# Setup work moved from VectorE to GpSimd, and attention weights loaded in four parts over two queues

## The chip, the cores and the metric

The kernel runs on one core of a Trainium2 chip. The metric is the device time of one execution in microseconds (us). Engines are named as the profile names them: PE is TensorE, PEld its weight load, DVE VectorE, ACT ScalarE, POOL GpSimd, SP SyncE; a q behind a name (SPq) is the engine's sequencer, which issues the DMAs.

## The reference

For 16 sequences of 128 rows by 256 columns, one gated cross-attention layer and one mixture-of-experts layer are computed, all in float32:

```python
x = x + tanh(g_xattn) * attention(layernorm(x), ctx, ctx, mask)   # 8 heads of 32, biases bq, bk, bv, bo
x = x + tanh(g_ffn) * experts(layernorm(x))                       # 8 experts, the best 2 of each row
# attention: softmax((q Wq + bq)(k Wk + bk) / sqrt(32), masked) (v Wv + bv) Wo + bo
# experts:   bids = sigmoid(x conf_w + conf_b) * wealth; softmax over the top 2 bids;
#            each expert: (silu(x gate) * (x up)) down, 256 -> 1024 -> 256
```

As the softmax sums to one, the kernel doesn't add bv to the values: it forms the product of bv and Wo once, adds bo, and puts the sum into the last matmul of the attention.

## The kernel before

The program has two stages. **Phase A** (`phase_a`) does the attention, the second norm, the choice of experts and the scatter of rows to the experts' regions in memory; **phase B** (`phase_b`) loops over the blocks of 128 rows of each expert and begins when every engine has finished phase A. Expert weights are split into a high and a low part; w_dn has two slots for the down weights, and slot 1 is zeroed in phase A.

Phase A is a software pipeline written out by hand. `STEPS` has 20 steps; in step k each engine works on row block k (one sequence), the rest of block k-1 and the second norm of block k-2, in the order of its own `step(k)`. An engine takes its instructions in order, so a wait holds all that stands behind it. For one block the chain is: `stats_1`, `moments_1` and `variances_1` (DVE, two blocks at a time), `rstd_1` (POOL), `norm_1` giving `xn` (DVE), its transpose (PE, L473), `xn_t` (ACT), `queries` (PE, L494), `queries_keys` giving `qk_t` (DVE), `scores` (PE, L510), `tops` giving the row maxima `ntop` (DVE, L644), `exponents` (ACT, L406), weight transposes (PE, L517), `attended` (PE), `attention_out` (PE) and `residual` (DVE). `masks` (PE, L502) puts the additive mask, made by POOL's `additive_mask`, under the scores, once the exponents of the block before are done.

The constants come by DMA. SP issues, in this order, x0, ctx0, `w_keys` (Wk and Wq side by side, 512 KB, its own semaphore keys_ld), `w_rest` (Wv, Wo and conf_w, 520 KB, counted on const_ld), mask 0, x1, ctx1, x2, x3 and on; ACT issues the small `b_cols` and the broadcast `vectors`, both counted on const_ld. PE waits for `w_keys` in step 0, does the keys of block 0, waits for all of const_ld, does the bias product bv Wo (L572, four matmuls) and then the values. DVE waits for const_ld ahead of `bqk_c` (L788), which stands before `norm_1(0)`; ACT waits for it ahead of its tanh, which stands before `values(0)`.

`biases` (DVE, from L790) adds bo to the product, and splits the 264 numbers into three bfloat16 parts, rounding and subtracting in turn; three multiplications with columns of the identity put the parts into rows 0 to 2 of `bias3`, which a matmul with ones adds up. A memset of w_dn's slot 1 (128x4096 float32, L806) follows. All of this stands in DVE's step 0 behind `tops(0)` and ahead of DVE's part of step 1. Its first user is `attention_out(0)` in step 1.

## Time and profile before

| what | us |
|---|---|
| median of 3 timed runs (587.1 to 587.76) | 587.2 |
| the profiled execution | 586.08 |
| its span in the trace | 584.3 |
| busy in the span: PE | 509.2 (87%) |
| DVE | 295.6 (51%) |
| ACT | 250.9 (43%) |
| POOL | 203.6 (35%) |

Phase A lasts until about 190 us of the span, phase B from there to its end. A matmul's end is modelled and matmuls are pipelined, so a group of matmuls is read from its start to the start of what follows. In the chain that ended last PE has 60% of the span; the longest pieces of that chain all lie behind 192 us.

### The profile page before, as it was taken

The page shows a single profiled execution, that of the slowest core. Times are in us where ns is not written, and L with a number is a line of the kernel's source. Part 1 is how long each engine was busy: PE and PEld are TensorE (multiplying, and loading weights), DVE is VectorE, ACT ScalarE, POOL GpSimd, SP SyncE. Part 2 cuts the span into 40 slices and gives each one's busy share as a digit, 9 for nine tenths or more (in the row PEclk, how much of TensorE's full clock was granted, in tenths as well). Part 3 has the DMA queues.
Part 4 walks back from the last instruction along what each step waited for, and adds up shares of the span by engine and source line. Part 5 has one row for each costly group of instructions (what it writes and reads, how often), then busy time and mean ns, then how long its engine had stood idle before and what let it go on. Part 6 is the DMA issues. An engine that isn't in the chain of part 4 may idle for free.

```text
span 584.3 us, 12035 instructions
## 1 busy us (share of the span) xinstructions
PE 509.2 (87%) x3223; PEld 418.8 (72%) x3224; DVE 295.6 (51%) x714; ACT 250.9 (43%) x660; POOL 203.6 (35%) x232
## 2 busy tenths in 40 slices
PE   4498898989950699989999999998999999999992
PEld 3377676767730477868888888887788888888871
DVE  1655877777742587683333333338533333333331
ACT  1346657576530576662323333327533333233230
POOL 3002355453335187392121221216832222121212
PEclk9789999999965699999999999999999999999996
DMA  8604122211112797771111211154311111111111
GB/s 294 237 29 137 48 90 94 71 38 47 47 55 82 213 313 249 234 243 27 27 27 27 27 27 27 27 174 114 99 27 28 27 27 27 27 27 27 29 25 18
DMA packets 26459, 49.86 MB, mean 85 GB/s; under 512 B 3264, under 2 KB 22848, under 8 KB 24384
## 3 DMA queue, kind: packets, MB, share of 16 engines
q1 hardware_dynamic: 17840, 32.57, 16.9%
q0 software_dynamic: 7296, 9.47, 9.6%
q10 hardware_dynamic: 1296, 7.48, 4.0%
q8 instruction: 13, 0.21, 0.2%
q14 instruction: 14, 0.11, 0.1%
HBM read 36.76 MB, written 12.75 MB: 85 GB/s over the span
## 4 chain that ended last, share of the span: by engine, by line
PE 60%; issue 2%; DVE 1%; DMA 1%; ACT 1%; POOL 0%; DVEq 0%; SPq 0%; POOLq 0%; ACTq 0%
PE ps_g L1018 19%; PE ps_u L1018 18%; PE ps_y L1034 11%; PE ps_t L1024 5%; PE ps_y L1033 5%; PE ps_x L1008 1%; PE ps_y L1036 1%; DVE meta L1164 1%; DMA out<-y_out,ids 1%; DVE x_lo L1166 1%; ACT x_hi L1092 1%; DMA xb<-expert_rows 0%; POOL out L1220 0%; POOL y_out L1236 0%; DVEq L1084 0%
## 5 line engine op out<-in xcount | busy, mean ns | idle before, releaser
L1171 DVE TENSOR_TENSOR act_s<-silu,ps_u 128x512 f32<-128x512 f32 x76 | 52.2, 687 | 176.5 <-ACT silu L1096 176.5
L1096 ACT ACTIVATE silu<-ps_g 128x512 f32<-128x512 f32 x76 | 45.4, 598 | 190.5 <-PE ps_u L1018 190.5
L1034 PE MATMUL ps_y<-w_dn,a_hi 128*128 (+1 forms) x312 | 117.3, 404 | 1.0 <-DVE y_ring L1182 1.0
L1235 POOL CAST ids<-meta 128x1 int32 x39 | 10.2, 261 | 200.6 <-DVE y_ring L1182 198.2
L1033 PE MATMUL ps_y<-w_dn,a_lo 128*128 (+1 forms) x273 | 79.6, 292 | 0.0
L1220 POOL DMA_INDIRECT out<-y_out,ids x40 | 64.6, 1615 | 30.7 <-POOL y_out L1236 30.4
L1018 PE MATMUL ps_g<-w_hi,x_hi 128*128 128x512 f32 x152 | 62.3, 410 | 8.0 <-DVE x_lo L1166 8.0
L1034 PEld LDWEIGHTS ps_y<-w_dn,a_hi 128*128 128x128 f32 x312 | 58.8, 189 | 9.7 <-DVE y_ring L1182 1.2
L1018 PE MATMUL ps_g<-w_hi,x_lo 128*128 128x512 f32 x152 | 60.9, 401 | 0.0
L1018 PE MATMUL ps_u<-w_hi,x_hi 128*128 128x512 f32 x152 | 60.7, 399 | 0.0
L1018 PE MATMUL ps_g<-w_lo,x_hi 128*128 128x512 f32 x152 | 60.5, 398 | 0.0
L1018 PE MATMUL ps_u<-w_lo,x_hi 128*128 128x512 f32 x152 | 60.3, 397 | 0.0
L1018 PE MATMUL ps_u<-w_hi,x_lo 128*128 128x512 f32 x152 | 60.0, 395 | 0.0
L1033 PEld LDWEIGHTS ps_y<-w_dn,a_lo 128*128 128x128 f32 x273 | 51.4, 188 | 1.8
L1175 DVE TENSOR_TENSOR a_lo<-ps_t,a_hi 128x512 fp32r<-128x512 f32 x77 | 52.5, 681 | 0.1
L406 ACT ACTIVATE pr<-ps_s,ntop 128x128 f32<-128x128 f32 x128 | 45.1, 378 | 14.8 <-DVE ntop L644 14.8
L116 POOL TENSOR_TENSOR w_dn<-raw,w_dn 128x1024 fp32r<-128x1024 f32 x16 | 42.8, 2682 | 22.4 <-ACT w_dn L112 22.4
L1100 ACT ACTIVATE a_hi<-ps_t 128x512 fp32r<-128x512 f32 x77 | 46.2, 600 | 0.0
L1024 PE MATMUL ps_t<-ident,act_s 128*128 128x128 f32 x308 | 46.1, 272 | 0.0
L338 POOL TENSOR_TENSOR rstd<-mv,minus_half 128x1 f32<-128x1 f32 x16 | 9.0, 563 | 93.3 <-DVE mv L681 93.3
L1024 PEld LDWEIGHTS ps_t<-ident,act_s 128*128 128x128 f32 x308 | 37.3, 141 | 5.2
L1018 PEld LDWEIGHTS ps_g<-w_hi,x_hi 128*128 128x128 f32 x152 | 28.9, 190 | 16.6 <-DVE x_lo L1166 10.7
(156 smaller groups left out, 943.7 us busy)
## 6 DMA issues: line engine op xcount, KB each, us to landing
raw<-in_w_experts SPq DMA_DIRECT2D x8, 2048.0 KB, 8.7
raw<-in_w_experts ACTq DMA_DIRECT2D x7, 1024.0 KB, 5.3
xb<-expert_rows SPq DMA_DIRECT2D x39, 129.0 KB, 2.1
x_all<-in_x SPq DMA_DIRECT2D x16, 128.0 KB, 2.2
ctx_s<-in_ctx_t SPq DMA_DIRECT2D x16, 128.0 KB, 2.1
out<-x SPq DMA_DIRECT2D x16, 128.0 KB, 1.7
expert_rows<-pad_rows SPq DMA_DIRECT2D x8, 129.0 KB, 2.7
mask_s<-in_mask SPq DMA_DIRECT2D x8, 128.0 KB, 2.3
```

Of the source, the lines that this page charges most:

```text
L116: eng.tensor_tensor(lo, src, hi.bitcast(F32), ALU.subtract).then_inc(done, 1)
L406: ins = act.activation(pr[:, b % 2, h, :], ps_s[:, j, m * S:(m + 1) * S], ACT.Exp, bias=ntop[:, b % 2, h:h + 1], accum_out=rsum[:, b % 2, ...
L1018: ins = pe.matmul(bank[:, :], x_part[:, kk, :], w_part[:, at:at + CH], start=(i == 0), stop=(i == len(passes) - 1))
L1024: ins = pe.transpose(ps_t[c][:, n * P:(n + 1) * P], act_s[c][:, n * P:(n + 1) * P], ident[:, :])
L1033: pe.matmul(ps_y2[:, 0:DM], a_lo[c][:, n, :], w[:, 0:DM], start=False, stop=False)
L1034: ins = pe.matmul(ps_y2[:, :], a_hi[c][:, n, :], w, start=(k == 0), stop=(k == KI - 1))
L1096: act.activation(silu[c][:, :], ps_g[c][:, :], ACT.Silu).then_inc(silu_ok, 1)
L1100: act.activation(a_hi[c][:, :, :].rearrange("p k s -> p (k s)"), ps_t[c][:, :], ACT.Copy).then_inc(a_hi_ok, 1)
L1171: dve.tensor_tensor(act_s[c][:, :], silu[c][:, :], ps_u[c][:, :], ALU.mult).then_inc(act_ok, 1)
L1175: dve.tensor_tensor(a_lo[c][:, :, :].rearrange("p k s -> p (k s)"), ps_t[c][:, :], a_hi[c][:, :, :].rearrange("p k s -> p (k s)").bitcast( ...
L1220: pool.indirect_dma_start(out[:, :], bass.IndirectOffsetOnAxis(ap=ids[:, 0:1].bitcast(U32), axis=0), y_out[:, :], None, compute_op=ALU.add ...
L1235: pool.tensor_copy(ids[:, :], meta[:, bass.ds(at(), 1), 1:2].rearrange("p a b -> p (a b)")).then_inc(ids_ok, 1)
```

## The change

- DVE keeps the sum of product and bo and one small copy. The split runs on POOL (`biases` there, four instructions, behind `additive_mask(0)` and the constants of POOL, ahead of POOL's step 0). The third part is no longer rounded on its own.
- The three parts are no longer put in place by multiplications: DVE copies one row of each into rows 0, 32 and 64 of `bias3` (`bias_rows`, in step 1 between `sums_wide(0)` and `queries_keys(1)`); POOL has zeroed `bias3` before.
- POOL zeroes w_dn's slot 1 behind its own constants, ahead of `rstd_1(0)`.
- `w_keys` and `w_rest` are loaded in four parts. SP issues Wk, x0, x1, Wv, mask 0, Wo with conf_w, ctx1, x2, x3 and on; ACT issues ctx0, Wq, `b_cols` and `vectors`. Each part of the first three has its own semaphore, for which keys, values and queries of block 0 wait.
- On PE the bias product moves from between keys and values of step 0 to the end of step 0, behind the scores, with its wait for const_ld.

```diff
--- before.py
+++ after.py
@@ -161,7 +161,7 @@
     wealth_s, gates = vectors_s[:, NB:NB + E], vectors_s[:, NB + E:NB + E + 2]
     tanh_g = sb("tanh_g", [P, 2])
     bias_f, bias_r = sb("bias_f", [P, NB]), sb("bias_r", [P, NB])
-    bias_p = [sb(f"bias_p{j}", [P, NB], BF16) for j in range(3)]
+    bias_p = [sb(f"bias_p{j}", [P, NB], BF16) for j in range(2)]
     bias_w = sb("bias_w", [P, NB])
     bias3 = sb("bias3", [P, NB], BF16)
 
@@ -203,7 +203,8 @@
     ps_slot = bank7[:, 0:2 * E]
 
     const_ld, const_pool, const_dve, const_act = sem("const_ld"), sem("const_pool"), sem("const_dve"), sem("const_act")
-    keys_ld, pad_st, bias_ps = sem("keys_ld"), sem("pad_st"), sem("bias_ps")
+    wk_ld, wq_ld, wv_ld, pad_st, bias_ps, bias_ok = (sem(n) for n in (
+        "wk_ld", "wq_ld", "wv_ld", "pad_st", "bias_ps", "bias_ok"))
     x_ld, ctx_ld = ([sem(f"{n}{p}") for p in range(LD_RING)] for n in ("x_ld", "ctx_ld"))
     mask_ld = [sem(f"mask_ld{p}") for p in range(2)]
     x1_st = [sem(f"x1_st{p}") for p in range(X1_RING)]
@@ -256,12 +257,13 @@
             sp.dma_start(mask_s[:, q % 2, :, :], mask[2 * q:2 * q + 2, :, :].rearrange("b p s -> p b s"))\
               .then_inc(mask_ld[q % 2], 16)
 
+        w_keys, w_rest = (g[n].rearrange("(k p) n -> p k n", p=P) for n in ("w_keys", "w_rest"))
+        sp.dma_start(wk_s, w_keys[:, :, 0:DM]).then_inc(wk_ld, 16)
         load_x(0)
-        load_ctx(0)
-        sp.dma_start(w_keys_s[:, :, :], g["w_keys"].rearrange("(k p) n -> p k n", p=P)).then_inc(keys_ld, 16)
-        sp.dma_start(w_rest_s[:, :, :], g["w_rest"].rearrange("(k p) n -> p k n", p=P)).then_inc(const_ld, 16)
+        load_x(1)
+        sp.dma_start(wv_s, w_rest[:, :, 0:DM]).then_inc(wv_ld, 16)
         load_mask(0)
-        load_x(1)
+        sp.dma_start(w_rest_s[:, :, DM:2 * DM + E], w_rest[:, :, DM:2 * DM + E]).then_inc(const_ld, 16)
         load_ctx(1)
         load_x(2)
         load_x(3)
@@ -317,6 +319,16 @@
         pool.tensor_copy(token[:, :], token_i[:, :]).then_inc(const_pool, 1)
         pool.wait_ge(const_pool, 11)
         pool.tensor_copy(ident_b[:, :], ident[:, :]).then_inc(const_pool, 1)
+        pool.memset(bias3[:, :], 0.0).then_inc(bias_ok, 1)
+        pool.memset(w_dn[:, 1, :, :, :].bitcast(F32), 0.0).then_inc(dn_split, 1)
+
+        def biases():
+            c = Chain(pool, bias_ok, 2)
+            pool.wait_ge(bias_ok, 2)
+            c.done(pool.tensor_copy(bias_p[0][:, :], bias_f[:, :]))
+            c.done(pool.tensor_tensor(bias_r[:, :], bias_f[:, :], bias_p[0][:, :], ALU.subtract))
+            c.done(pool.tensor_copy(bias_p[1][:, :], bias_r[:, :]))
+            c.done(pool.tensor_tensor(bias_w[:, :], bias_r[:, :], bias_p[1][:, :], ALU.subtract))
 
         def additive_mask(q):
 
@@ -363,6 +375,7 @@
         pool.tensor_scalar(pad_id[:, :], token[:, 0:1], float(T), None, ALU.add).then_inc(const_pool, 1)
         pool.tensor_scalar(run[:, 0, :], iota_e[:, :], float(REGION // P), None, ALU.mult).then_inc(const_pool, 1)
         pool.wait_ge(const_pool, 15)
+        biases()
 
         def step(k):
             if is_row(k - 1):
@@ -385,6 +398,8 @@
 
     @block.scalar
     def _(act):
+        act.dma_start(ctx_s[:, 0, :, :], ctx_t[0, :, :, :]).then_inc(ctx_ld[0], 16)
+        act.dma_start(wq_s, g["w_keys"].rearrange("(k p) n -> p k n", p=P)[:, :, DM:2 * DM]).then_inc(wq_ld, 16)
         act.dma_start(b_cols[:, :], g["b_heads"]).then_inc(const_ld, 16)
         act.dma_start(vectors_s[:, :], g["vectors"].partition_broadcast(P)).then_inc(const_ld, 16)
 
@@ -475,6 +490,8 @@
 
         def keys(b):
             pe.wait_ge(ctx_ld[b % LD_RING], 16 * (b // LD_RING + 1))
+            if b == 0:
+                pe.wait_ge(wk_ld, 16)
             after(pe, qk_ok, b)
             for m in range(KD):
                 for kk in range(KD):
@@ -482,6 +499,8 @@
                               start=(kk == 0), stop=(kk == KD - 1))
 
         def values(b):
+            if b == 0:
+                pe.wait_ge(wv_ld, 16)
             for kk in range(KD):
                 ins = pe.matmul(ps_v, ctx_s[:, b % LD_RING, kk, :], wv_s[:, kk, :], start=(kk == 0), stop=(kk == KD - 1))
             ins.then_inc(v_ps, 1)
@@ -489,6 +508,8 @@
         def queries(b):
             pe.wait_ge(xnt_ok, b + 1)
             pe.wait_ge(v_ok, b + 1)
+            if b == 0:
+                pe.wait_ge(wq_ld, 16)
             for m in range(KD):
                 for kk in range(KD):
                     ins = pe.matmul(ps_qk[:, m, :], wq_s[:, kk, m * P:(m + 1) * P], xn_t[:, b % 2, kk, :],
@@ -540,7 +561,7 @@
         def attention_out(b):
             pe.wait_ge(att_ok, b + 1)
             if b == 0:
-                pe.wait_ge(const_dve, 3)
+                pe.wait_ge(bias_ok, 9)
             pe.matmul(ps_y, ones[:, :], bias3[:, 0:DM], start=True, stop=False)
             for kk in range(KD):
                 ins = pe.matmul(ps_y, att_t[:, kk, :], wo_s[:, kk, :], start=False, stop=(kk == KD - 1))
@@ -562,16 +583,8 @@
             ins.then_inc(z_ps, 1)
 
         def step(k):
-            if k == 0:
-                pe.wait_ge(keys_ld, 16)
             if is_row(k):
                 keys(k)
-                if k == 0:
-                    pe.wait_ge(const_ld, 16 * N_CONST)
-                    for kk in range(KD):
-                        ins = pe.matmul(ps_y, b_cols[:, 2 * KD + kk:2 * KD + kk + 1].to_broadcast([P, P]),
-                                        wo_s[:, kk, :], start=(kk == 0), stop=(kk == KD - 1))
-                    ins.then_inc(bias_ps, 1)
                 values(k)
             if is_row(k - 1):
                 pe.wait_ge(exp_ok, 2 * k - 1)
@@ -603,12 +616,18 @@
                 scores(k)
             if is_row(k - 2):
                 confidence(k - 2)
+            if k == 0:
+                pe.wait_ge(const_ld, 16 * N_CONST)
+                for kk in range(KD):
+                    ins = pe.matmul(ps_y, b_cols[:, 2 * KD + kk:2 * KD + kk + 1].to_broadcast([P, P]),
+                                    wo_s[:, kk, :], start=(kk == 0), stop=(kk == KD - 1))
+                ins.then_inc(bias_ps, 1)
             if is_row(k - 1):
                 attention_out(k - 1)
 
         for k in STEPS:
             step(k)
-        pe.wait_ge(dve_end, 10)
+        pe.wait_ge(dve_end, 1)
         pe.matmul(ps_slot[:, 0:E], ones[:, :], run[:, 0, :], start=True, stop=True).then_inc(counts_ps, 1)
 
     @block.vector
@@ -788,23 +807,17 @@
         dve.tensor_scalar(bqk_c[:, :], b_cols[:, 0:2 * KD], ROOT, None, ALU.mult).then_inc(const_dve, 1)
 
         def biases():
-
-            c = Chain(dve, dve_end, 0)
             dve.wait_ge(bias_ps, 1)
-            dve.wait_ge(const_pool, 15)
-            c.mark(dve.tensor_tensor(bias_f[:, 0:DM], ps_y, vectors_s[:, 0:DM], ALU.add))
-            c.done(dve.tensor_copy(bias_f[:, DM:NB], vectors_s[:, DM:NB]))
-            c.done(dve.tensor_copy(bias_p[0][:, :], bias_f[:, :]))
-            c.done(dve.tensor_tensor(bias_r[:, :], bias_f[:, :], bias_p[0][:, :], ALU.subtract))
-            c.done(dve.tensor_copy(bias_p[1][:, :], bias_r[:, :]))
-            c.done(dve.tensor_tensor(bias_f[:, :], bias_r[:, :], bias_p[1][:, :], ALU.subtract))
-            c.done(dve.tensor_copy(bias_p[2][:, :], bias_f[:, :]))
-            c.done(dve.tensor_scalar(bias_w[:, :], bias_p[0][:, :], ident[:, 0:1], None, ALU.mult))
-            c.done(dve.scalar_tensor_tensor(bias_w[:, :], bias_p[1][:, :], ident[:, 1:2], bias_w[:, :], ALU.mult, ALU.add))
-            dve.scalar_tensor_tensor(bias3[:, :], bias_p[2][:, :], ident[:, 2:3], bias_w[:, :], ALU.mult, ALU.add)\
-               .then_inc(const_dve, 1)
-            dve.memset(w_dn[:, 1, :, :, :].bitcast(F32), 0.0).then_inc(dn_split, 1)
-            dve.sem_inc(const_dve, 1)
+            dve.wait_ge(bias_ok, 1)
+            dve.tensor_tensor(bias_f[:, 0:DM], ps_y, vectors_s[:, 0:DM], ALU.add).then_inc(const_dve, 1)
+            dve.tensor_copy(bias_f[:, DM:NB], vectors_s[:, DM:NB]).then_inc(const_dve, 1)
+            dve.wait_ge(const_dve, 3)
+            dve.sem_inc(bias_ok, 1)
+
+        def bias_rows():
+            dve.wait_ge(bias_ok, 6)
+            for j, part in enumerate((bias_p[0], bias_p[1], bias_w)):
+                dve.tensor_copy(bias3[32 * j:32 * j + 1, :], part[32 * j:32 * j + 1, :]).then_inc(bias_ok, 1)
 
         def step(k):
             front = choose(front_pair(k)) if front_pair(k) is not None else 9 * (lambda: None,)
@@ -824,6 +837,8 @@
             back[3]()
             if is_row(k - 1):
                 sums_wide(k - 1)
+            if k == 1:
+                bias_rows()
             if is_row(k):
                 if k == 0:
                     dve.wait_ge(const_dve, 1)
@@ -863,7 +878,7 @@
 
         for k in STEPS:
             step(k)
-        base = 9
+        base = 0
         dve.wait_ge(weigh, WEIGH * NP)
         dve.sem_inc(dve_end, 1)
         chain = Chain(dve, dve_end, base + 1)
```

## Rows read from the trace of the kernel before

**Rows 1.** the page: busy tenths of TensorE in 40 slices of the span

```profile
PE   4498898989950699989999999998999999999992
```

**Rows 2.** timeline, steps 1 and 2: start, length, instruction, [idle before, releaser], us

```profile
21.33 0.61 PE L502 MATMUL ps_s<-mask_b,ident_b 128*128 128x256 bf16 x4 [0.75 <-ACT pr L406]
...
22.92 3.47 DVE L806 MEMSET w_dn<- 128x4096 f32 x1 [0.80 <-issue]
...
26.81 0.38 DVE L633 TENSOR_SCALAR xn<-x_all,mv,rstd 128x256 f32<-128x256 f32 x1
...
27.25 0.69 PE L473 MATMUL bank<-ident,xn 128*128 128x128 f32 x2 [5.31 <-DVE xn L633]
...
28.58 1.91 PE L494 MATMUL bank<-xn_t,w_keys_s 128*128 128x128 f32 x8
...
32.95 1.22 DVE L644 TENSOR_REDUCE ntop<-ps_s 128x8 f32<-128x1024 f32 x1 [0.45 <-PE ps_s L510]
...
39.83 0.69 DVE L639 SCALAR_TENSOR_TENSOR qk_t<-bank,bqk_c 128x512 f32<-128x512 f32 x1 [1.99 <-PE bank L494]
...
41.37 1.23 DVE L644 TENSOR_REDUCE ntop<-ps_s 128x8 f32<-128x1024 f32 x1 [0.22 <-PE ps_s L510]
```

**Rows 3.** windows: stretch, busy of the five engines, granted clock, DMA share, GB/s

```profile
27.00:32.00 5.00, 4.75 (x36) 3.99 (x36) 1.29 (x4) 1.37 (x3) 0.00 (x0) 0.50 0.04 13
```

**Rows 4.** timeline, the first, third and last of VectorE's ten bias operations

```profile
18.25 0.41 DVE L795 TENSOR_TENSOR bias_f<-bank,vectors_s 128x256 f32<-128x256 f32 x1
...
18.77 0.30 DVE L797 CAST bias_p<-bias_f 128x264 bf16<-128x264 f32 x1
...
21.62 0.49 DVE L804 SCALAR_TENSOR_TENSOR bias<-bias_p,ident,bias_w 128x264 bf16<-128x264 bf16 x1
```

**Rows 5.** timeline, step 0

```profile
7.91 2.05 PE L481 MATMUL bank<-ctx_s,w_keys_s 128*128 128x128 f32 x8 [7.91 <-DMA w_keys_s<-in_w_keys]
...
9.75 1.91 PE L572 MATMUL bank<-w_rest_s,b_cols 128*128 128x256 f32 x4
...
11.45 1.31 PE L486 MATMUL bank<-w_rest_s,ctx_s 128*128 128x256 f32 x4
...
11.71 0.61 DVE L633 TENSOR_SCALAR xn<-x_all,mv,rstd 128x256 f32<-128x256 f32 x1 [0.79 <-POOL rstd L334]
...
11.76 1.10 POOL L325 TENSOR_SCALAR mask_b<-mask_s 128x256 bf16<-128x256 int32 x1
...
14.29 1.16 PE L494 MATMUL bank<-xn_t,w_keys_s 128*128 128x128 f32 x8 [0.47 <-ACT xn_t L393]
...
17.10 1.23 DVE L644 TENSOR_REDUCE ntop<-ps_s 128x8 f32<-128x1024 f32 x1 [0.85 <-PE ps_s L510]
```

**Rows 6.** timeline of SP, the issues of w_rest and of x1

```profile
2.22 0.47 SPq L262 DMA_DIRECT2D w_rest_s<-in_w_rest  x1
...
3.25 0.75 SPq L247 DMA_DIRECT2D x_all<-in_x  x1
```

**Rows 7.** DMA issues: queue, count, KB each, us to landing; the same two

```profile
w_rest_s<-in_w_rest SPq DMA_DIRECT2D x1, 520.0 KB, 7.1
...
x_all<-in_x SPq DMA_DIRECT2D x1, 128.0 KB, 6.7
```

**Rows 8.** list of waits, 46 to 160 us: waiter, waited for, total us, times, longest

```profile
POOL rows L344 <- DMA expert_rows<-rows,pos: 0.5, 1, 0.5
```

**Rows 9.** groups of GpSimd by shape: count, busy us, mean ns, idle before

```profile
L303 POOL MEMSET ident<- 128x128 f32 x1 | 0.2, 204 | 0.3 <-POOLq L1294 0.3
...
L304 POOL MEMSET pad_rows<- 128x258 f32 x1 | 0.3, 315 | 0.0
...
L1236 POOL COPY y_out<-y_ring 128x256 f32 x39 | 18.6, 477 | 0.0
...
L116 POOL TENSOR_TENSOR w_dn<-raw,w_dn 128x1024 fp32r<-128x1024 f32 x16 | 42.8, 2682 | 22.4 <-ACT w_dn L112 22.4
...
L334 POOL TENSOR_TENSOR rstd<-mv,minus_half 128x2 f32<-128x2 f32 x8 | 5.8, 729 | 7.7 <-DVE mv L627 7.7
```

## The prediction, made before the result was known

> **What bounds the kernel now.** I read the page's slices first. After about 190 us PE is nearly full and nothing of the change is there, but in the first two slices of 14.6 us it is busy four tenths of the time [rows 1]. So I went to the timeline of the first 45 us and asked of each gap which wait ended last in it.
>
> The large gap is between step 0 and step 1. `tops(0)` starts at 17.10 and ends at 18.33. VectorE then runs the ten operations of `biases`, back to back from 18.25 to 22.11, and the memset of w_dn, 3.47 us from 22.92 to 26.39; only then comes the normalisation of row 1 (26.81). PE has finished the masks of step 1 at 21.94 and stands until 27.25: its transpose waited 5.31 us for `xn`. While it stands, the granted clock falls to 0.50, the lower of its two levels, and the eight query matmuls after the gap take 1.91 us where step 0 paid 1.16 [rows 2 to 5]. From the end of `tops(0)` to the start of `tops(1)` (32.95) the kernel needs 14.62 us; from the end of `tops(1)` (34.17) to `tops(2)` (41.37) it needs 7.20, and step 2 carries more work. VectorE is thus the bound of this one stretch by its order, not by its load.
>
> The second gap is the start. PE begins at 7.91, released by w_keys; w_rest, issued at 2.22, lands 7.1 us later at 9.32; row x1, issued at 3.25, lands 6.7 later at 9.95. PE then does the keys (2.05), the bias product (1.91 for four matmuls) and the values, which end at 12.76; `xn` of row 0 ends at 12.32. The bias product and half of w_rest sit ahead of work that needs neither [rows 5 to 7].
>
> After step 1 the list of waits from 46 to 160 us has one DMA in it, 0.5 us on GpSimd [rows 8]. The steps follow each other, and phase B starts when phase A ends, so I let a shift at step 1 pass to the end undiminished.
>
> **The change part by part.** *The step-1 stretch.* Eight of VectorE's ten bias operations and the memset leave it; what stays after `tops(0)` are the sum and the small copy, about 0.55 us (18.25 to 18.77, the start of the next) [rows 4]. Then come stats and moments of row 2 and `xn(1)`, some 1.2 us, done about 1.9 us after `tops(0)`, well ahead of the exponentials (3 us in step 1: PE's masks start at 21.33). So step 1 should run like step 2: 14.62 - 7.20 = **7.4 us** less, if the new wait is covered.
>
> The new wait is `bias_rows`, on VectorE in front of `queries_keys(1)`; queued behind it are that instruction, `attended(0)` and `tops(1)`, and PE's scores wait for the first. In step 2 `queries_keys` starts 5.66 us after the previous `tops` ends (39.83 - 34.17); this is the deadline. GpSimd starts its four operations at +0.55, or at up to +1.2 if the bias product, which PE now does behind the scores, takes 1.91 again, 0.7 more than `tops(0)` beside it. The trace has no such operation. A cast is priced by the nearest copy, 0.48 for 256 columns; a subtraction by line 116, 2.68 for 1024 columns, so 0.69 for 264, of which I make 0.8 for a fixed part [rows 9]. Two of each are 2.6, four semaphore hops 0.4 to 1.2: 3.4 in the middle, ending at about +4.0. Three one-row copies on VectorE cost at most 0.30 each (the 264-column cast): +4.9, inside the deadline by 0.8. Bounds: at zero it gains nothing more; at the price of the mask conversion (1.10 for 256 columns [rows 5]) four operations are 4.5, and the end is +7.2, 1.5 us late. Behind the chain on GpSimd wait `additive_mask(1)` (first needed in step 2) and, through it, SP's third later mask load, the second expert load and the store of row 0's result; all have several us.
>
> The trace shows that the two engines disturb each other: `xn(0)` took 0.61 us beside GpSimd's mask conversion, `xn(1)` 0.38 without it [rows 2, 5]. At 0.23 for each of three or four VectorE operations that is under 1 us, and it hits work with slack. The Trainium skill, *Advanced Engine Details and Errata* (VectorE Performance Modes), says that two-port VectorE instructions and GpSimd ones interfere or block each other, which speaks against moving this work to GpSimd. Were GpSimd held for all the 1.5 us or so of VectorE work in this window, the chain would end about 0.7 us late and the sum would be 7.7 instead of 8.4; the 0.23 above is milder.
>
> *The memset on GpSimd.* 128 columns took 0.20 and 258 took 0.32, so 0.85 ns a column and 3.6 us for 4096 [rows 9], from about 3.6 to 7.2. Behind it wait `rstd_1(0)` and the first mask; they need x1, not before about 8.2 (below), so it is covered. At the price of a subtraction (2.6 ns a column) it would last 10.7, to 14.3, and `xn(0)` would end some 3.3 us later than now. I take 3.6: the same kind of operation.
>
> *The loads.* Ahead of `wv` stand now Wk, x0, x1 and itself on SP, 768 KB, and up to 524 KB on ScalarE's queue: 1292 KB, against 1428 KB for w_rest. The two loads after w_rest, 256 KB, landed in 0.63 us (9.32 to 9.95), 0.32 for 128 KB, so `wv` lands near 9.0. By its place in the order (fourth issue, 2.22 + 7.1) it is 9.3; if the second queue cost nothing, 7.7. The last constant, Wo with conf, has 1684 KB ahead: 10.0; by its place (sixth, as x1) also 10.0. That is 0.6 later than now, and VectorE's `bqk_c` and ScalarE's tanh wait for it. x1 with 1024 KB is at 8.3 [rows 6, 7]. Wk, by the same rule with 512 KB ahead, lands at 7.0 or sooner; nothing ends on it, as the 2.05 us of keys are then done when `wv` lands. Runs of 1 KB instead of 2 KB cost little, as the rate just used is that of x1 and the mask, whose runs are no longer than that.
>
> So PE: the bias product, four matmuls of the values' shape, ran from the landing of w_rest at 9.32 to 11.66, in 2.34 us; values that start at 9.0 at that price end at 11.4, against 12.76: 1.4 earlier. `xn(0)`: 10.0 + 0.16 + 0.61 = 10.8, masks at about 11.0, both in time. If PE's clock rises later for having stood between keys and values, the queries cost up to 0.75 more [rows 2, 5]. I take **1.0 us**, with -0.5 and 2.3 as ends. The Trainium skill, *DMA: Bandwidth & Descriptors* (Issuing engines are not separate DMA queues), says that a second issuing engine only saves the time to issue. By it the order of the parts alone would pay; taking nothing at all for the loads leaves 7.4. An issue does take 0.47 us in the timeline, and my sum counts both queues' bytes.
>
> *Nothing else.* One bias tile less, other semaphores and PE's last wait cost nothing: the same instructions follow. SP keeps its count less one, so the first expert load comes some 0.5 earlier.
>
> **Sum.** 7.4 + 1.0 = 8.4 us off the profiled execution's 586.08 (span 584.3 plus 1.8): 577.7. That execution was 1.1 below the median of the three timed runs, 587.2, to which I refer: **578.8**.
>
> **The rivals.** (a) The loads gain nothing: Wo and `wv` land together near 10 or later, as x1 now does. For it: the last constant stands behind more bytes. Against it: PE no longer does 1.91 us of bias product there. Gain 7.0, 580.2.
> (b) PE stays at the lower level through steps 0 and 1, as keys and values are torn apart: queries +0.75, scores and transposes +0.5, and bias product, keys and values of step 1, some 1.7 us longer, push the weight transposes and the masks 1.3 past the exponentials. For it: the granted clock at 0.50 for the 5 us after the gap [rows 3]. Against it: PE then works without a pause. Gain 7.4 - 1.3 - 0.2 = 5.9, 581.3.
> (c) GpSimd's chain takes the place of the memset: with f32 and bf16 operands mixed, which no row has, it takes 7 us and `bias_rows` ends at +8.5. Gain 5.5, 581.7.
> (d) It doesn't do what it says: the stretch was cover for something later. Against it: PE's own wait names `xn`. 587.2.
> (e) Slower: the same chain at the price of line 334, where a GpSimd operation costs 0.73 us for two columns [rows 9]. From +14.1 on (four operations of 3 us each) `bias_rows` holds `tops(1)` longer than the memset did; at 5 us each it is +22, some 8 us late: 595. Against it: that row raises to a power, line 116 subtracts.
>
> **How the numbers follow.** Forecast 0.55, (a) 0.18, (b) 0.13, (c) 0.07, (d) 0.04, (e) 0.03. The range goes from 576.3, the loads at 2.3 with the profiled run's scatter, to 582.3, past (c). A measurement can tell 0.2% (1.2 us): faster 0.93, the same 0.04, slower 0.03.
>
> **What would show it.** In the new profile: no wait of PE over 1 us for `xn` in step 1; granted clock 1.00 from 22 to 33; `tops(1)` 7.2 to 7.5 us after `tops(0)`; GpSimd's four operations between 0.4 and 0.9 each; the values ending near 11.5 and `tops(0)` starting near 16. The prediction is wrong if VectorE's idle time before `qk_t` in step 1 is released by GpSimd, or if later steps have grown by what the first two lost.

## The result and the profile after

The changed kernel takes 577.25 us in the median of four runs (577.21 to 578.85), the kernel before 587.15 beside it (four runs, 586.2 to 587.76): a ratio of 0.9842, 95% interval 0.9816 to 0.9868 (the pairs in brackets behind later ratios are such intervals too). The forecast was 578.8, its range 576.3 to 582.3. The profiled execution took 577.27, its span 575.5; that of before 586.08 and 584.3. So the two profiles lie 8.8 us apart and the medians 9.9; the 1.1 between is the distance of before's profiled execution from its median.

PE's busy slices and its granted clock, from the page of the kernel after:

```profile
PE   4898989889720999899999999998999999999992
...
PEclk9999999999975899999999999999999999999997
```

The second slice has gone from four tenths to eight, the first has not moved [rows 1]. The pause between steps 0 and 1 is gone, much of the one at the start is left. The clock's dip (7, 5, 8) lies around 160 to 190 us, where phase A ends.

The timeline after, step 0 and step 1 (start, duration, engine, line, operation, idle time before and its releaser):

```profile
3.44 3.51 POOL L323 MEMSET w_dn<- 128x4096 f32 x1
...
9.52 2.08 PE L505 MATMUL bank<-w_rest_s,ctx_s 128*128 128x256 f32 x4 [3.14 <-DMA w_rest_s<-in_w_rest]
...
13.35 1.56 PE L515 MATMUL bank<-xn_t,w_keys_s 128*128 128x128 f32 x8 [0.47 <-ACT xn_t L408]
...
16.57 1.23 DVE L663 TENSOR_REDUCE ntop<-ps_s 128x8 f32<-128x1024 f32 x1 [0.85 <-PE ps_s L531]
...
18.40 0.40 POOL L328 CAST bias_p<-bias_f 128x264 bf16<-128x264 f32 x1 [5.58 <-DVEq L815]
...
18.89 0.69 POOL L329 TENSOR_TENSOR bias_r<-bias_f,bias_p 128x264 f32<-128x264 f32 x1
...
18.99 0.74 DVE L652 TENSOR_SCALAR xn<-x_all,mv,rstd 128x256 f32<-128x256 f32 x1
...
20.12 0.68 POOL L331 TENSOR_TENSOR bias_w<-bias_r,bias_p 128x264 f32<-128x264 f32 x1
...
21.85 0.37 DVE L820 CAST bias<-bias_w 1x264 bf16<-1x264 f32 x1
...
22.24 1.16 PE L515 MATMUL bank<-xn_t,w_keys_s 128*128 128x128 f32 x8
...
23.44 0.69 DVE L658 SCALAR_TENSOR_TENSOR qk_t<-bank,bqk_c 128x512 f32<-128x512 f32 x1 [1.22 <-PE bank L515]
...
24.98 1.22 DVE L663 TENSOR_REDUCE ntop<-ps_s 128x8 f32<-128x1024 f32 x1 [0.22 <-PE ps_s L531]
```

`tops(1)` starts 7.18 us after `tops(0)` has ended (17.80), where it was 14.62 [rows 2]. `xn(1)` is done at 19.73, and PE, which waited 5.31 for it [rows 2], does not wait. The last of GpSimd's four operations ends at 20.80, the last row copy on VectorE at 22.22, and `queries_keys(1)` starts at 23.44, released by PE. The granted clock is 1.00 in all of the first 45 us. In before it stood at 0.50 for ten of them, twice what [rows 3] show; a window of before:

```profile
22.30:32.40 10.10, 5.15 (x40) 4.39 (x44) 5.66 (x8) 1.37 (x3) 0.00 (x0) 0.50 0.46 187
```

To see where the 8.8 us come from, the profiles are cut at five marks: `tops(0)`, `tops(1)` and `tops(15)` start, phase B issues its first load (`xb`), the span ends. The table has all kernels of this study, one profile each; "to xb", from `tops(15)` to phase B's first load, is called the tail below. "Fall" is how long after the start of `tops(15)` the granted clock goes from 1.00 to 0.50, read in windows of 0.1 us (the expectations of e6 quote coarser readings).

| kernel | tops(0) | to tops(1) | to tops(15) | to xb | to the end | span | fall |
|---|---|---|---|---|---|---|---|
| before | 17.10 | 15.85 | 126.50 | 32.62 | 392.23 | 584.3 | 6.2 |
| after | 16.57 | 8.41 | 126.34 | 31.06 | 393.12 | 575.5 | 13.1 |
| e1_old_loads | 17.19 | 8.41 | 126.42 | 33.65 | 392.53 | 578.2 | 3.9 |
| e2_vector_setup | 16.85 | 15.67 | 126.53 | 32.75 | 392.20 | 584.0 | 5.9 |
| e3_memset_back | 16.83 | 12.15 | 126.42 | 30.77 | 393.33 | 579.5 | 13.1 |
| e4_bias_back | 16.09 | 9.56 | 126.50 | 33.16 | 392.99 | 578.3 | 4.7 |
| e5_vectors_last | 13.68 | 8.41 | 126.41 | 32.97 | 393.23 | 574.7 | 4.9 |
| e6_shift_1 | 16.06 | 8.42 | 127.31 | 33.64 | 393.67 | 579.1 | 4.2 |
| e7_shift_2 | 17.32 | 8.42 | 129.86 | 33.20 | 392.20 | 581.0 | 3.0 |
| e8_start | 15.58 | 8.41 | 126.33 | 33.00 | 393.38 | 576.7 | 5.3 |
| e9_after_again | 16.65 | 8.41 | 126.38 | 31.18 | 393.28 | 575.9 | 13.1 |
| e10_vectors_again | 13.40 | 8.42 | 126.38 | 32.30 | 392.60 | 573.1 | 7.1 |
| e11_fill_tail | 15.80 | 9.25 | 126.41 | 30.91 | 392.73 | 575.1 | 34.9 |
| e12_one_queue | 16.15 | 9.29 | 126.34 | 33.78 | 392.84 | 578.4 | 4.3 |

From before to after: 0.53 at the start, 7.44 in the stretch, 0.16 in steps 1 to 15, 1.56 in the end of phase A, and 0.89 lost in phase B; the sum is 8.8. The last two terms had no place in the forecast. These are the windows of after around them (us from:to, length, then PE, PEld, DVE, ACT and POOL busy, granted clock, DMA share, GB/s):

```profile
150.00:164.00 14.00, 7.57 (x84) 5.23 (x83) 8.67 (x37) 5.91 (x25) 5.26 (x6) 1.00 0.16 56
...
164.50:169.00 4.50, 0.66 (x6) 0.47 (x5) 3.20 (x25) 0.38 (x2) 2.72 (x3) 0.50 0.16 59
...
187.00:191.00 4.00, 4.00 (x11) 3.03 (x11) 2.36 (x2) 1.80 (x2) 0.00 (x0) 0.50 0.91 340
```

PE is half idle in these last steps of phase A, its clock falls in them, and phase B begins at 0.50. After keeps 1.00 until 13.1 us behind `tops(15)`, before until 6.2. The first load of phase B, in the timeline of after:

```profile
182.38 0.36 SPq L985 DMA_DIRECT2D xb<-expert_rows  x1
```

### The profile page after: what moved, and what is told of

Same layout as the page of the kernel before. It is cut to its first block, busy times and chain, and to the rows that moved or that the text cites. A ratio compares the mean times of both kernels' runs of the same rounds, so it can differ in the third digit from the quotient of the medians.

```text
span 575.5 us, 12038 instructions
## 1 busy us (share of the span) xinstructions
PE 506.7 (88%) x3223; PEld 416.4 (72%) x3224; DVE 290.3 (50%) x708; ACT 250.7 (44%) x660; POOL 209.2 (36%) x238
## 4 chain that ended last, share of the span: by engine, by line
PE 61%; issue 2%; DVE 1%; DMA 1%; ACT 1%; POOL 0%; DVEq 0%; SPq 0%; POOLq 0%; ACTq 0%
PE ps_g L1033 19%; PE ps_u L1033 19%; PE ps_y L1049 11%; PE ps_t L1039 5%; PE ps_y L1048 5%; PE ps_x L1023 1%; PE ps_y L1051 1%; DMA out<-y_out,ids 1%; DVE meta L1179 1%; DVE x_lo L1181 1%; ACT x_hi L1107 1%; DMA xb<-expert_rows 0%; POOL out L1235 0%; POOL y_out L1251 0%; DVEq L1099 0%
## 5 line engine op out<-in xcount | busy, mean ns | idle before, releaser
L116 DVE TENSOR_TENSOR w_lo<-raw,w_hi 128x1024 fp32r<-128x1024 f32 x28 | 34.3, 1266 | 7.2 <-ACT w_hi L112 7.0
```

The costliest lines, as they stand in the source:

```text
L116: eng.tensor_tensor(lo, src, hi.bitcast(F32), ALU.subtract).then_inc(done, 1)
```

## The experiments

**Which half of the change pays.** e1 keeps the GpSimd work and loads the weights as before; e2 keeps the loads and gives VectorE all of its ten operations and the memset back.

```
e1: - act.dma_start(ctx_s[:, 0, :, :], ...)    # and Wq: off ScalarE's queue
    + load_ctx(0)                              # SP: x0, ctx0, Wk+Wq whole, w_rest whole, mask0, x1
    - pe.wait_ge(wv_ld, 16)
    + pe.wait_ge(const_ld, 16 * N_CONST)
e2: - pool.memset(w_dn[:, 1, ...], 0.0)        # and biases() on GpSimd, bias_rows() on VectorE
    + c.done(dve.tensor_copy(bias_p[0], bias_f))   # the ten operations of before
    + dve.memset(w_dn[:, 1, ...], 0.0)
```

> The changed kernel with the loads of before: SP issues x0, ctx0, the whole of w_keys, the whole of w_rest, mask 0, x1; ScalarE only the two small ones; the bias product stays behind the scores. Theory (the 0.53 us that tops(0) came earlier is the bias product gone from in front of the values, not the loads): w_rest lands at 9.3, values end near 11.6, x1 at 9.95 makes xn(0) end near 12.3, tops(0) starts at 16.6 to 16.8, time 577.3 to 578. Rival (the loads in four parts are what moved the start): tops(0) back to 17.1 or later, 577.8 to 579. The stretch from tops(0) to tops(1) is 7.2 us in both.

> The changed kernel with the whole bias split and the memset of w_dn back on VectorE between tops(0) and step 1, the loads in four parts and the late bias product kept. Theory (the gain is the stretch between tops(0) and tops(1)): the stretch is 14.5 us again, PE waits some 5 us for xn(1) and its granted clock falls to 0.50, time 584.5 to 586. Rival (half the gain or more comes from loads and start): 581 or less.

e2 took 585.92 us, a ratio to before of 0.9995 (0.9975 to 1.0014). Its stretch is 15.67. The timeline of e2, PE's transpose of row 1:

```profile
27.00 0.69 PE L476 MATMUL bank<-ident,xn 128*128 128x128 f32 x2 [5.32 <-DVE xn L640]
```

The old wait is back to 0.01 us, the clock falls to 0.50 again (25.0 to 31.9), and with it goes the whole gain: the new loads and the late product alone are worth nothing that the times show.

e1 took 582.13, ratio 0.9921 (0.9896 to 0.9946), above the ranges of both theory and rival: it keeps the stretch, 8.41 as after's, but in the medians only 4.7 of the 9.9 us. Its `tops(0)` starts at 17.19, which is before's, though the bias product no longer stands in front of it. The timeline of e1, step 0:

```profile
13.09 0.60 PE L517 MATMUL ps_s<-mask_b,ident_b 128*128 128x256 bf16 x4 [1.24 <-POOL mask_b L335]
...
17.19 1.23 DVE L657 TENSOR_REDUCE ntop<-ps_s 128x8 f32<-128x1024 f32 x1 [0.85 <-PE ps_s L525]
```

PE waits 1.24 us for the mask: GpSimd converts it (11.84 to 12.94) behind `rstd`, and `rstd` needs row x1, which in the old order is loaded last. So the product moved out of the way bought nothing alone, against my theory. That the start's half microsecond belongs to the loads is likely and not shown. In the seven profiles with the new loads and after's step 0 (after, e2, e3, e4, e6, e7 and e9) `tops(0)` starts between 16.06 and 17.32, 16.62 in the mean, where the two with the old loads have 17.10 and 17.19. In each of the seven it starts 5.5 us, plus the time of the queries, behind the start of the values; the values start between 9.27 (e4) and 10.00 (e7), and the same eight query matmuls take from 1.16 (e6) to 1.98 us (e3). Of the 4.9 us between e1 and after in the medians the start is 0.6, and the end of phase A 2.6 (33.65 for 31.06); phase B gives 0.6 back, and e1's profiled execution lay 2.2 under its median. A window of e1 and its first load of phase B show the earlier fall and the later mark:

```profile
156.00:169.00 13.00, 7.98 (x43) 5.71 (x43) 5.70 (x33) 2.76 (x10) 4.78 (x6) 0.50 0.14 51
```

```profile
185.67 0.36 SPq L979 DMA_DIRECT2D xb<-expert_rows  x1
```

**Which piece of the stretch.** e3 puts only the memset back on VectorE, e4 only the bias operations.

```
e3: - pool.memset(w_dn[:, 1, :, :, :].bitcast(F32), 0.0).then_inc(dn_split, 1)
    + dve.memset(w_dn[:, 1, :, :, :].bitcast(F32), 0.0).then_inc(dn_split, 1)   # behind the bias sum
e4: - biases()        # on GpSimd
    - bias_rows()     # on VectorE
    + c.done(dve.tensor_copy(bias_p[0][:, :], bias_f[:, :]))   # and seven more on VectorE
```

> The changed kernel with the memset of w_dn alone back on VectorE, behind the two bias operations that stayed there. Theory (one queue of VectorE work with 1.6 us of slack: xn(1) was done at 19.73 and PE came to it at 21.36): 3.5 to 4.2 us more on VectorE make xn(1) 1.9 to 2.6 us late, tops(1) later by that, time 579.2 to 580. Rival (the clock makes the price: any pause of PE of a few us drops it to 0.50): 4 us and more, 581.5 or above, granted clock 0.50 in some of 22 to 30 us.

> The changed kernel with the ten bias operations back on VectorE, the memset left on GpSimd. Theory (1.6 us of slack): eight operations, 3.4 us, come back, xn(1) is 1.7 us late, time 578.9 to 579.5; with the memset alone (the kernel next to this one) the two losses add up to about 4, not to the 7.4 that both cost together, because each alone has the slack to itself and PE's clock stays up. Rival (the losses of the two parts simply add up to 7.4): 580.5 or above.

e3 took 583.36 (0.9942, 0.9923 to 0.9962), e4 580.86 (0.9905, 0.9880 to 0.9929). The stretch grows by 3.74 in e3 and by 1.15 in e4. The timeline of e3:

```profile
23.84 0.44 PE L487 MATMUL bank<-ident,xn 128*128 128x128 f32 x2 [2.17 <-DVE xn L651]
...
24.75 1.71 PE L514 MATMUL bank<-xn_t,w_keys_s 128*128 128x128 f32 x8
```

one window of it:

```profile
25.50:28.50 3.00, 3.00 (x35) 2.25 (x38) 1.12 (x2) 0.39 (x1) 0.00 (x0) 0.50 1.01 431
```

and the timeline of e4:

```profile
22.01 0.44 PE L477 MATMUL bank<-ident,xn 128*128 128x128 f32 x2 [1.09 <-DVE xn L641]
...
22.92 1.16 PE L504 MATMUL bank<-xn_t,w_keys_s 128*128 128x128 f32 x8
```

In e4 PE stands 1.09 us and the stretch costs 1.15: the pause is the price, and the queries still take 1.16. In e3 it stands 2.17, the granted clock falls to 0.50 behind the pause, the queries take 1.71, and the stretch costs 3.74, so 1.6 more than the pause. My theory priced the memset at its pause alone; the rival, that the clock adds to it, is what e3 shows. The two single costs make 4.9, both together 7.26 (15.67 less 8.41). The pauses alone make 3.26, together 5.32: in after `xn(1)` is done at 19.73 and PE comes to it at 21.36, and each move back by itself has these 1.6 us of slack, both together have them once, which explains the difference to within 0.4 and is what I expected for e4. The clock comes on top, at 0.50 for none of e4, 3.4 us of e3 and 6.8 of e2: beyond the pause the stretch costs 0.1, 1.6 and 1.9. The time of e4, 580.86, lies in the rival's range all the same; in the profiles it is the tail that puts it there (33.16 for 31.06).

**Why the loads gave 0.5 and not 1.0.** `wv` landed 7.2 us after its issue, at 9.5, though no more than 1.3 MB, itself counted, were issued ahead of it. The load of `vectors`, one row of 1.1 KB copied to 128 partitions, was on ScalarE's queue at that time. e5 issues it last on SP; e8 also reorders step 0 around the earlier data; e10 is e5 again; e12 takes e5 and puts every part on SP.

```
e5: - act.dma_start(vectors_s[:, :], ...partition_broadcast(P))
    + sp.dma_start(vectors_s[:, :], ...partition_broadcast(P))    # behind Wo
e8: e5, and b_cols with a semaphore of its own; in step 0 the transposes of xn
    ahead of the values, the masks behind the queries, tanh behind xn_t;
    the memset on GpSimd behind the first mask
e12: e5, and - act.dma_start(...)  + sp.dma_start(...)  for ctx0 and Wq
```

> The changed kernel with one DMA moved: the broadcast of vectors (137 KB) is issued by SP behind Wo instead of by ScalarE behind b_cols. Theory (while that broadcast is under way, 5.5 to 8.5 us in the changed kernel's profile, all DMA together moves 100 to 280 GB/s instead of 370, so it is what makes wv land at 9.5): wv lands near 6.2, values follow the keys at once, the last constant still lands near 10, and tops(0) starts 1.0 to 1.8 us earlier, 14.8 to 15.6. Rival (wv waits for its place in line, whatever is beside it): wv lands at 9 or later, tops(0) stays within 0.4 of 16.6.

> The changed kernel with its start rearranged: vectors behind Wo on SP; b_cols on a semaphore of its own, so that xn(0) and bqk_c wait for it and not for Wo; in step 0 PE turns xn ahead of the values and does the masks behind the queries, ScalarE copies xn_t before the values and does its tanh behind them; GpSimd zeroes w_dn behind the first mask. Theory (the start is bound by wv, and then by Wo through the one semaphore for all constants): queries start near 9.5 instead of 13.35, tops(0) at 12.5 to 14.0 instead of 16.57, time 2.5 to 4 us under the changed kernel's but for the clock's 1.5. Rival (something else, the mask or the first variance, binds the start): tops(0) at 15.5 or later.

> The kernel with the broadcast of vectors behind Wo, once more, on one chip with the changed kernel: tops(0) came 2.9 us earlier with it. Theory: its median lies 2 to 3.5 us under that of the changed kernel run beside it, as both have the same spread of the clock. Rival (the end of phase A gives it back, as its span of 574.7 against 575.5 could suggest): within 1 us.

> The kernel with vectors behind Wo, and all parts on SP: Wk, ctx0, x0, x1, Wq, Wv, mask 0, Wo, vectors; ScalarE issues b_cols only. Theory (both queues share the DMA engines; the second one only spares SP two issues of 0.45 us ahead of wv): wv lands 0.5 to 1.0 us later, tops(0) at 13.9 to 14.8 instead of 13.7, time within 1.2 us. Rival (two queues move more bytes at once): wv at 8 us or later, tops(0) at 15 or later.

The DMA issues of after (what, queue, count, KB, us to landing):

```profile
w_rest_s<-in_w_rest SPq DMA_DIRECT2D x1, 256.0 KB, 7.2
vectors_s<-in_vectors ACTq DMA_DIRECT2D x1, 137.0 KB, 6.2
```

and of e5:

```profile
w_rest_s<-in_w_rest SPq DMA_DIRECT2D x1, 256.0 KB, 4.2
```

The sixth microsecond in the windows of after:

```profile
5.00:6.00 1.00, 1.00 (x7) 1.00 (x6) 0.58 (x3) 0.00 (x0) 1.00 (x1) 1.00 0.44 121
```

and of e5:

```profile
5.00:6.00 1.00, 1.00 (x7) 1.00 (x6) 0.61 (x2) 0.00 (x0) 1.00 (x1) 1.00 1.06 340
```

The timeline of e5, values, queries and `tops(0)`:

```profile
6.62 2.07 PE L505 MATMUL bank<-w_rest_s,ctx_s 128*128 128x256 f32 x4 [0.23 <-DMA w_rest_s<-in_w_rest]
...
10.87 1.16 PE L515 MATMUL bank<-xn_t,w_keys_s 128*128 128x128 f32 x8 [0.47 <-ACT xn_t L408]
...
13.68 1.23 DVE L663 TENSOR_REDUCE ntop<-ps_s 128x8 f32<-128x1024 f32 x1 [0.85 <-PE ps_s L531]
```

With the broadcast among the first loads the DMA engines moved 121 GB/s in the sixth microsecond, with it behind them 340; `wv` lands in 4.2 us instead of 7.2, and `tops(0)` starts 2.9 us earlier (13.40 in e10). The place of the broadcast was the cause, as expected, the size well above the 1.0 to 1.8 I had written. e5 changes its order and its queue at once, and how it slows the loads beside it no run here shows. The times do not show a gain: e5 took 576.71 (0.9836, 0.9820 to 0.9852), but e10, the same kernel, 579.25 (574.88 to 579.9; 0.9879, 0.9865 to 0.9893), where the kernel after, repeated beside it as e9, took 578.0 (577.63 to 581.98; 0.9866, 0.9844 to 0.9887). So e10 lies 1.25 over e9 instead of 2 to 3.5 under it, and its own executions spread over 5 us, more than the start is worth.

> The changed kernel as it is, once more, beside the other three. Theory (where PE's clock falls at the end of phase A differs from one execution to the next): the runs spread over 577 to 580, wider than the 577.2 seen so far, and if the fall comes 3 to 6 us behind tops(15) in the profiled one the way from there to phase B is 32.5 to 33.7 instead of 31.1. Rival (577.2 is this kernel's own time): median within 0.3 of 577.2.

e9 spread as its theory said, with one execution at 581.98, and its median lies 0.8 from 577.2, outside the rival's 0.3. Its profiled execution had the late fall again (13.1), with a tail of 31.18.

e8 took 578.03 (0.9846, 0.9829 to 0.9862), and `tops(0)` started at 15.58 where I expected 12.5 to 14.0. Its timeline:

```profile
8.45 0.69 PE L491 MATMUL bank<-ident,xn 128*128 128x128 f32 x2 [2.06 <-DVE xn L661]
...
11.37 2.05 PE L518 MATMUL bank<-xn_t,w_keys_s 128*128 128x128 f32 x8 [0.52 <-issue]
...
14.28 1.24 PE L534 MATMUL ps_s<-qk_t 32*128 32x128 f32 x16
```

The reordering made PE stand 2.06 us for `xn` before the values, and then every matmul of step 0 ran at the slow price: queries 2.05 and scores 1.24, where e5 paid 1.16 and 0.73. The waits went, the price took them back. The rival had named 15.5 or later, but for another reason, a mask or a variance that binds the start.

e12 took 579.92 (0.9874, 0.9854 to 0.9894), the same as e10. Its values, in the timeline:

```profile
7.66 2.08 PE L505 MATMUL bank<-w_rest_s,ctx_s 128*128 128x256 f32 x4 [1.22 <-DMA w_rest_s<-in_w_rest]
```

They start at 7.66 on the landing of `wv`, e5's at 6.62, e10's at 6.99, and those of e11 below, which has e5's loads, at 7.25: the second queue brings the data about 0.4 to 1.0 us earlier. The Trainium skill, *DMA: Bandwidth & Descriptors* (Issuing engines are not separate DMA queues), says that issuing from several engines saves the issue time alone; two issues of 0.45 to 0.50 us left the SP queue's way in e5, and about as much or less was gained, so the trace agrees. What that is worth at `tops(0)` this pair doesn't tell: it starts at 16.15 and not at the 13.9 to 14.8 expected, but e12's queries ran at the slow price (2.08) and e10's took 1.16.

**Does a shift pass to the end?** The tail of phase A differs by up to 3 us between kernels with the same instructions in it. e6 and e7 shift it on purpose, with a useless memset of 1400 or 2800 columns on VectorE ahead of `tops(3)`.

```
+ if k == 3:
+     dve.wait_ge(dn_split, 1)
+     dve.memset(w_dn[:, 1, ...][:, 0:1400], 0.0).then_inc(shift_ok, 1)   # e7: 0:2800
```

> The changed kernel with a second, useless memset of 1400 columns on VectorE in step 3, ahead of tops(3): everything behind it comes some 1.0 to 1.2 us later and nothing else changes. Theory (when PE's granted clock falls at the end of phase A and rises at the start of phase B doesn't move along with the kernel's stages; the later it falls behind tops(15), the shorter the way from there to phase B: 31.1 us with the fall 12.8 us behind, 33.7 with 3.5): tops(15) is 1.0 to 1.2 later, but the way from tops(15) to the first load of phase B differs from 31.06 by 0.5 to 2.6 us, by where the fall comes. Rival (the stages carry the clock with them): that way stays 31.1 within 0.2 and the span is 576.5 to 576.8.

> The same with 2800 columns, 2.2 to 2.4 us later. Theory: again the way from tops(15) to phase B lies between 30.7 and 33.7 and goes by the place of the fall, longer where it falls sooner behind tops(15); from there to the end 392.2 to 393.4, longer where the clock rises later. Rival: 31.1 and 393.1, both within 0.2, span 577.7 to 578.0.

e6 took 580.28 (0.9888, 0.9872 to 0.9905), e7 580.92 (0.9889, 0.9866 to 0.9912), 3.0 and 3.7 us over after's 577.25, and 2.3 and 2.9 over the 578.0 of its repeat, with whose ratio the intervals overlap. The shift itself is 1.0 in e6 and 3.5 in e7 (127.31 and 129.86 against 126.34; the longer one made two steps late, more than I had allowed). The tail is 33.64 and 33.20 instead of 31.06, the clock falling 4.2 and 3.0 us behind `tops(15)` instead of 13.1. So in the profiles an addition of 1.0 us came with 3.6 more of span (579.1 for 575.5). That it was the shift which moved the fall is not shown, since kernels without one have the early fall too (table). The rival, that the stages carry the clock with them and the tail stays within 0.2 of 31.1, fits neither profile; phase B took 393.67 and 392.20.

That the fall makes the length of the tail, all fourteen profiles show together. From `tops(15)` to PE's last matmul of phase A, the counts, it is 17.5 to 17.7 us in the four where the clock falls late (after, e3, e9, e11) and 19.4 to 20.4 in the ten others, the more the sooner it falls (19.41 in e10, 20.40 in e7); from that matmul to `xb` it is 12.8 to 13.6 in all of them. The last `attention_out` alone takes 1.03 us in the four and 1.91 in the ten. The timeline of after:

```profile
159.49 1.03 PE L567 MATMUL bank<-w_rest_s,att_t 128*128 128x256 f32 x4
```

and of e10, where the clock had fallen at 155.4:

```profile
156.80 1.91 PE L567 MATMUL bank<-w_rest_s,att_t 128*128 128x256 f32 x4
```

e11 therefore holds the clock: it is e5 with 163 useless matmuls (161 in the expectation) into an idle bank where PE stands in the last steps of phase A and behind its last matmul, and 14 useless transposes ahead of phase B.

```
+ def fill(n):
+     for _ in range(n):
+         pe.matmul(bank4[:, DM:2 * DM], ones[:, :], mask_b[:, 1, ...], start=True, stop=True, ...)
+ fill(100)     # behind the counts; 63 more ahead of them, in three of the last steps and behind these
```

> The same with idle PE filled: in the last steps of phase A, behind its last matmul, and at the start of phase B, useless matmuls (161 of 256 columns, 14 turns of the identity) stand where PE would wait; what they write is never read. Theory (the time from tops(15) to the end varies with PE's granted clock alone): the clock stays at 1.00 from 150 to 195 us or falls late, the way from tops(15) to phase B is 30.5 us or less, from there to the end 390.5 to 391.5 instead of 392.2 to 393.4, and the median lies 2.5 to 4 us under the kernel without them, with less spread. Rival (useless matmuls in front of real ones cost what the clock gives): no gain, or slower by up to 2 us.

It took 575.14 (572.19 to 576.88), ratio 0.9785 (0.9761 to 0.9808): below the kernels run beside it (e9, e10, e12), with an interval that touches none of theirs, 2.9 us under the repeated after and 4.1 under e10, its own base. The spread did not become smaller, against the theory: 4.7 us, where e10 has 5.0. Windows of e11:

```profile
170.00:180.00 10.00, 10.00 (x92) 8.76 (x90) 0.16 (x2) 0.00 (x0) 4.50 (x5) 1.00 0.27 92
...
186.00:190.00 4.00, 3.65 (x9) 2.92 (x10) 2.62 (x3) 2.00 (x2) 0.00 (x0) 0.57 0.78 264
```

and its queries of step 0 in the timeline:

```profile
11.56 2.07 PE L515 MATMUL bank<-xn_t,w_keys_s 128*128 128x128 f32 x8 [0.47 <-ACT xn_t L408]
```

The clock stays at 1.00 through the end of phase A, where after and e5 stand at 0.50 in the same ten microseconds. The tail takes 30.91 (expected 30.5 or less); but the clock falls at 186.4, just as phase B sets in, and phase B takes 392.73, not the 390.5 to 391.5 expected. That this fall is the reason is not shown: e2, with the clock at 0.50 when phase B sets in, took 392.20. The profile thus shows the clock held and some 1.4 to 2.1 us of tail gained (32.30 and 32.97 in e10 and e5); the rest of the 4.1 it does not place. Its span is even 2.0 longer than e10's, which was the fastest of its five executions and did the queries of step 0 at the fast price; e11's profiled execution was the slowest of its five and began `tops(0)` 2.4 later.

## Why the prediction was right, and where it was not

**The stretch, 7.4: right, and by its reasons.** Measured 7.44. e2, without it, gains nothing; PE's wait named the cause truly, and rival (d) falls.

**GpSimd's chain and the wait for it: right, with the sizes on the safe side.** Casts 0.40 (0.48 said), subtractions 0.69 and 0.68 (0.8), four hops together 0.4. It ends 3.0 us after `tops(0)`, not 4.0, the row copies at 4.4, not 4.9; the deadline of 5.66 is met (`queries_keys(1)` at 5.64). Rivals (c) and (e) fall with these rows. The bound from the same kind of operation, line 116 scaled by its columns [rows 9], was the good one; the price of raising to a power was not.

**The disturbance: right and hidden.** `xn(1)` took 0.74 beside the subtraction, 0.38 before [rows 2]: 0.36, where 0.23 was said. The chain was not held up, so the milder of the two readings weighed there is the one to use.

**The memset: right in its price, covered for another reason.** 3.51 us (3.6 said), from 3.44 to 6.95, behind it `rstd` at 7.06. It was to be covered because x1 would not land before 8.2; x1 landed earlier, and `rstd`'s input was ready at 6.97. The room is behind it: `xn(0)` starts at 10.60, once the last constant has landed. On VectorE it cost 3.74 of path (e3), more than its own 3.47 [rows 2].

**The loads, 1.0: half of it.** The failing step is the uniform landing rate of 0.32 us for 128 KB. Wk landed at 4.2 and x1 near 5.7 (8.3 said), `wv` at 9.5 (9.0 said), the last constant at 10.5 (10.0). The early loads run at 349 to 373 GB/s, and then the broadcast takes the rate down to 121, which e5 shows. The order was priced by bytes, and one of the loads is dear for another reason than its bytes. The values ended at 11.6 (11.4 said; 12.76 before), so 1.16 us were there, and 0.63 went again behind them: queries 1.56 where [rows 5] have 1.16, masks 1.06 where e1 has 0.60. This fits the later rise of the clock that the prediction had as a risk, by the prices alone, since the granted clock reads 1.00 there; in e11 and e12 the queries pay the whole of it (2.07 and 2.08), with a stretch of 9.25 and 9.29: rival (b) in part, worth 0.9 in the stretch where I gave it 1.3. Rival (a) had `wv` and Wo land together near 10 and the loads lose 0.4; they landed at 9.5 and 10.5, and the start came 0.5 earlier. That is half-way between the forecast's 1.0 and no gain at all, and with the spread of `tops(0)` shown above one profile settles no more.

**"A shift at step 1 passes to the end undiminished": wrong.** The list of waits [rows 8] had no DMA to swallow a shift, and that was right; what I did not look at is PE's clock where phase A runs out. Between profiles of kernels that differ in the first steps alone, the tail moved by up to 3.0 us (30.77 in e3 to 33.78 in e12). In after it fell out well: 1.56 gained, 0.89 lost in phase B. So 577.25 lies under 578.8 for a reason that the sum did not hold: 0.5 less at the start, 0.16 and 0.7 more from the steps and the phases' border, and 1.1 because before's profiled execution lay under its median and after's did not (the forecast had carried that distance over). That the sum came so near is in part luck: a tail gain that it did not hold made up for the loads that fell short. The repeat e9 gives 578.0 and 0.9866, some 8 us for the forecast's 8.4.

**What stays open.** Why the clock falls 3 to 7 us behind `tops(15)` in ten of the kernels and 13 behind it in after, its repeat and e3, and what decides whether step 0 runs at the fast or the slow price. No kernel here changes these alone. The order of the kernel's work does not decide it by itself: e5, e10 and e11 have the same start, and their queries of step 0 take 1.16, 1.16 and 2.07 us.

## What to carry to other kernels

Where one engine is the bound by its order and not by its load, price the moved work by rows of the same kind of operation on the new engine and compare its end with the start of the first reader in the next undisturbed step: that gave 7.4 for 7.44. Price a load order by what is under way beside each load, not by bytes ahead of it, and put a broadcast of a small row behind the loads that the first matmuls need: here that brought the first step 2.9 us forward, though the kernel's time does not show it. Before a shift is booked as passing to the end, look at the granted clock at every border of stages; at the one here up to 3 us came and went between kernels with the same work behind their first steps.

## What the runs showed of the hardware

- With a broadcast of one 1.1 KB row to 128 partitions among the first loads, all loads together moved 121 and 214 GB/s in two microseconds in which 340 and 347 were moved with it issued last.
- The granted clock reads 1.00 from the first microsecond, yet in after the key matmuls of step 0 take 2.05 us, those of step 1 1.05. The Trainium skill, *TensorE: Matmul & The Clock Gate* (What's actually happening), says that the lower rate of 1.2 GHz is the default and that activity lifts it; the durations agree with that, the column at the start does not.
- The end of phase A up to PE's last matmul took 17.5 to 17.7 us where the granted clock fell 13 us or more behind `tops(15)`, and 19.4 to 20.4 where it fell 3 to 7 us behind it.
- Matmuls whose result nobody reads, put where PE stands at the end of phase A, made the kernel faster: ratio 0.9785 against 0.9879.
